# The way into an attention pass: batch 0 alone in line, context projected in the tail of the layer before, eight banks

### Which function is being tuned?

```python
x = x + tanh(g_xattn[0]) * L0_xattn(layernorm(x), ctx)          # self-contained attention, 16 heads
x = x + tanh(g_ffn[0])   * L0_ffn(layernorm(x))                 # 4 experts of 512, top 2
x = x + tanh(g_xattn[1]) * L1_xattn(ctx, layernorm(x))          # below; this is the pass whose start is changed
x = x + tanh(g_ffn[1])   * L1_ffn(layernorm(x))                 # 8 experts of 341 and a shared one, top 4

def L1_xattn(ctx, latents):                                     # ctx: 64 rows, latents: 256 rows of 128, per batch
    ctx, latents = layer_norm(ctx), layer_norm(latents)
    q = latents @ Wq                                            # 512 wide: 8 heads of 64
    k, v = split(concat([ctx, latents]) @ Wkv)                  # 320 keys
    q, k = l2norm(q) * q_scale, l2norm(k) * k_scale             # per head
    attn = softmax(where(mask, q @ k.T * 8, -max))
    return layer_norm((attn @ v) @ Wo)
```

### What does the change do?

- Rows, transposes and `kv_hi`/`kv_lo` of batch 0 are made first and alone; those of batch 1 follow after the first scores. `lat32` is computed by VectorE from a second transposed copy in another bank, where ScalarE did it.
- The context's projection stands before the last two down products of expert layer 0, its square and norm in the tail of the layer.
- `START` has k before q and v, no work of batch 1, and a bank of its own for nearly every piece. Keys of batch 0 are scaled by VectorE from PSUM, in halves, with no copy by ScalarE ahead. All four squares come before the copies.
- k of batch 1 (2 tiles) moves to the ramp, q, its turns and v of batch 1 into slots 0 to 3.
- Four low parts of the next weights are made by GpSimd ahead of slot 0 instead of in the slots. Setup of key rows and scales moves into expert layer 0.
- The residual of both expert layers is added by batch, from two banks.

```diff
-        START = [("p", "q", 0), ("p", "q", 1), ("p", "k", 0), ("p", "k", 1), ("tq", 0, 0), ("tq", 0, 2),
-                 ("p", "v", 0), ("p", "v", 1), ("p", "k", 2), ("p", "k", 3), ("tc", 0, 0), ("tk", 0, 0), ("tk", 0, 2)]
-        RAMP = [("p", "q", 2), ("p", "q", 3)]
-
-        BESIDE_SLOT = {0: ([], [("tq", 1, 0), ("tq", 1, 2)]),
-                       1: ([("p", "v", 2), ("p", "v", 3)], [("tk", 1, 0), ("tk", 1, 2)]),
+        START = [("p", "k", 0), ("p", "k", 1), ("p", "q", 0), ("p", "q", 1), ("tc", 0, 0), ("p", "v", 0), ("p", "v", 1),
+                 ("tq", 0, 0), ("tq", 0, 2), ("tk", 0, 0), ("tk", 0, 2)]
+        START_BANK = dict(zip(START, (5, 2, 6, 4, 1, 0, 3, 6, 4, 7, 5)))
+        RAMP = [("p", "k", 2), ("p", "k", 3)]
+
+        BESIDE_SLOT = {0: ([], [("p", "q", 2), ("p", "q", 3)]),
+                       1: ([], [("tq", 1, 0), ("tq", 1, 2)]),
+                       2: ([("tk", 1, 0)], [("tk", 1, 2)]),
+                       3: ([("p", "v", 2), ("p", "v", 3)], []),
                        4: ([], [("o", 0, 0)])}
...
             pool.wait_ge(c_rq, 1)
+            pool.wait_ge(c_kc, 1)
+            pool.wait_ge(c_lo, 1)
...
+            for u in range(W1_IN_L0, W1_IN_L0 + W1_IN_START):
+                if u == W1_IN_L0 + 2:
+                    pool.wait_ge(c_rq, 2)
+                w1_lo_part(u)
...
                 for v in range(L.units):
                     if L.down_slot(v) >= L.units:
+                        if L is L0 and v >= L.units - 2:
+                            c_context(v - L.units + 2)
                         down(v)
...
             def pass_c():
-                pe.wait_ge(c_xn, 1)
-                for t in range(TILES):
-                    mm = pe.transpose(bank[7][:, t * P:(t + 1) * P], xn[:, t, :], eye[:, :])
-                mm.then_inc(c_t, 1)
-                keep_clock_up(1)
+                turn_rows(0)
+                keep_clock_up(1, parts=2, to=2)
                 pe.wait_ge(c_hi, 1)
-                for w in START:
+                for w in START[:2]:
+                    c_work(w)
+                pe.wait_ge(c_lo, 1)
+                for _, _, t in START[:2]:
+                    pe.matmul(bank_of(("p", "k", t))[:, :], kv_lo[:, t * P:(t + 1) * P], wa_hi[:, INNER:2 * INNER],
+                              start=False, stop=True).then_inc(c_proj, 1)
+                for w in START[2:]:
                     c_work(w)
                 c_scores(0, 0)
+                turn_rows(1)
                 c_scores(0, 1)
-                for t in range(2):
-                    c_work(RAMP[t])
-                    c_scores(1, t)
+                c_scores(1, 0)
+                c_work(RAMP[0])
+                c_scores(1, 1)
+                c_work(RAMP[1])
...
             ffn(L0, w0_hi, w0_lo, lambda u: pe.wait_ge(w0_lo_made, u + 1))
-            c_context()
-            keep_clock_up(3)
+            keep_clock_up(2, to=1)
             pass_c()
...
             def pass_c():
                 c_context_in()
-                c_inputs()
-                act.wait_ge(c_setup, 1)
-                for w in START:
+                c_inputs(0)
+                for w in START[:4]:
+                    c_square(w)
+                for w in (("p", "q", 0), ("p", "q", 1), ("tc", 0, 0), ("tq", 0, 0), ("tq", 0, 2), ("p", "v", 0),
+                          ("tk", 0, 0), ("tk", 0, 2), ("p", "v", 1)):
                     c_work(w)
+                c_inputs(1)
                 c_exps(0, 0)
                 c_exps(0, 1)
...
+            def c_low(b):
+
+                part = slice(b * NT, (b + 1) * NT)
+                if L_BANKS[b] == N_BANKS[b]:
+                    dve.wait_ge(c_hi, b + 1)
+                else:
+                    dve.wait_ge(c_tl, 1)
+                link(dve.tensor_scalar(lat32[:, part], bank[L_BANKS[b]][:, 0:NT], col("ln_l_w"), col("ln_l_b"), ALU.mult,
+                                       ALU.add))
+                dve.wait_ge(c_hi, b + 1)
+                dve.tensor_tensor(kv_lo[:, part], lat32[:, part], kv_hi[:, part].bitcast(F32), ALU.subtract)\
+                   .then_inc(c_lo, 1)
...
+                if b == 0:
+                    for h0 in (0, H1 // 2):
+                        for t in range(2):
+                            ins_ = scaled(k32[:, t, :], bank_of(("p", "k", t))[:, :], sum_at("k", t), h0, h0 + H1 // 2)
+                        ins_.then_inc(c_kn, 1)
+                    for t in (2, 3):
+                        ins_ = dve.tensor_scalar(xn[:, t, :], tile(t), mv[:, t, 0:1], rqb[:, 1, e0 + t - 2:e0 + t - 1],
+                                                 ALU.subtract, ALU.mult)
+                    ins_.then_inc(c_xn, 1)
+                    return
...
             def pass_c():
 
-                dve.wait_ge(S_OF[L0.name].x, NB)
-                row_stats(range(TILES))
-                rows_in(slice(0, TILES), 1.0 + LN_EPS, LN_EPS * LN_EPS).then_inc(c_xn, 1)
-                dve.wait_ge(c_csq, 1)
-                c_sum(0, sq[:, 1, :])
-                c_setup_all()
-                dve.wait_ge(c_lat32, 1)
-                dve.tensor_tensor(kv_lo[:, :], lat32[:, :], kv_hi[:, :].bitcast(F32), ALU.subtract).then_inc(c_lo, 1)
+                residual(L0, 0)
+                dve.wait_ge(S_OF[L0.name].x, 1)
+                row_stats((0, 1))
+                rows_in(slice(0, 2), 1.0 + LN_EPS, LN_EPS * LN_EPS).then_inc(c_xn, 1)
+                residual(L0, 1)
+                c_low(0)
+                dve.wait_ge(S_OF[L0.name].x, 2)
+                row_stats((2, 3))
                 for w in START[:4]:
                     c_work(w)
                 c_norms(0)
-                for w in START[4:]:
-                    c_work(w)
                 c_masked(0, 0)
                 c_masked(0, 1)
+                c_reciprocals(0, 0)
+                c_low(1)
+                c_reciprocals(0, 1)
                 c_masked(1, 0)
-                c_reciprocals(0, 0)
-                c_reciprocals(0, 1)
                 c_masked(1, 1)
```

More of the change, by code:

```diff
@@ L129 @@
 W0_PIECES, WA_PIECES, W1_PIECES = by_units(L0, W0_UNITS), pieces(WA_COLS, WA_COLS // 2), by_units(L1, W1_UNITS)
-W0_EARLY, W0_NEXT, W1_IN_L0 = 10, 2, 5
+W0_EARLY, W0_NEXT, W1_IN_L0, W1_IN_START = 10, 2, 5, 4
 def constants():
@@ L253, in build @@
         h_hi, h_lo = (sb(n, [P, HS_BUFS, TOK], F32R, scope=scope_b) for n in ("h_hi", "h_lo"))
-        acc = sb("acc", [P, TOK], scope=scope_b)
         lg, lgd, gex = (sb(n, [P, TILES, E1], scope=scope_b) for n in ("lg", "lgd", "gex"))
@@ L259, in build @@
         gT = sb("gT", [P, TOK], F32R, scope=scope_b)
+        acc = sb("acc", [P, TOK], scope=scope_b)
         w0_raw, w0_lo, w0_hi = split_weights("w0", L0.cols, scope_b)
@@ L286, in build @@
         kc32, vc32 = (sb(n, [P, INNER], scope=scope_c) for n in ("kc32", "vc32"))
-        key_row = sb("key_row", [P, NB, KEYS], scope=scope_c)
         lat32 = sb("lat32", [P, TOK], scope=scope_c)
@@ L299, in build @@
         ocT = sb("ocT", [P, NB, 4, NT], scope=scope_c)
+        key_row = sb("key_row", [P, NB, KEYS], scope=scope_c)
         yn = sb("yn", [P, 2, P], scope=scope_c)
@@ L349, in build @@
             "c_ctx_values"))
-        c_setup, c_xn, c_t, c_lat32, c_hi, c_lo, c_proj, c_qk, c_sq, c_ss, c_v, c_rq, c_kcn, c_kn, c_turned, c_tq, c_tk = (
+        c_xn, c_t, c_tl, c_hi, c_lo, c_proj, c_qk, c_sq, c_ss, c_v, c_rq, c_kcn, c_kn, c_turned, c_tq, c_tk = (
             sem(n) for n in (
-                "c_setup", "c_rows", "c_rows_turned", "c_lat32", "c_kv_hi", "c_kv_lo", "c_projected", "c_qk_read",
+                "c_rows", "c_rows_turned", "c_rows_turned_too", "c_kv_hi", "c_kv_lo", "c_projected", "c_qk_read",
                 "c_squares", "c_sums", "c_values_read", "c_norms", "c_ctx_keys_normed", "c_keys_normed", "c_qk_turned", "c_qT", "c_kT"))
@@ L371, in build @@
         G_BANKS = (5, X_BANK)
-        START = [("p", "q", 0), ("p", "q", 1), ("p", "k", 0), ("p", "k", 1), ("tq", 0, 0), ("tq", 0, 2),
-                 ("p", "v", 0), ("p", "v", 1), ("p", "k", 2), ("p", "k", 3), ("tc", 0, 0), ("tk", 0, 0), ("tk", 0, 2)]
-        RAMP = [("p", "q", 2), ("p", "q", 3)]
-        BESIDE_SLOT = {0: ([], [("tq", 1, 0), ("tq", 1, 2)]),
-                       1: ([("p", "v", 2), ("p", "v", 3)], [("tk", 1, 0), ("tk", 1, 2)]),
+        Y_TURNED = (X_BANK, 5)
+        C_BANKS = (A_BANKS[L0.units % 2], B_BANKS[(L0.units - 3) % 3])
+        START = [("p", "k", 0), ("p", "k", 1), ("p", "q", 0), ("p", "q", 1), ("tc", 0, 0), ("p", "v", 0), ("p", "v", 1),
[6 more added lines that the diff above has]
+                       3: ([("p", "v", 2), ("p", "v", 3)], []),
                        4: ([], [("o", 0, 0)])}
         END = [("o", 1, 0)]
-        WORK = START + RAMP + [w for both in BESIDE_SLOT.values() for part in both for w in part] + END
+        REST = RAMP + [w for both in BESIDE_SLOT.values() for part in both for w in part] + END
+        WORK = START + REST
         QK_TILES = [w for w in WORK if w[0] == "p" and w[1] != "v"]
```

(172 more changed lines are left out.)

### What did one profiled run look like?

One profiled execution on the slowest core, in us unless ns is written; L12 is line 12 of the kernel. 1 busy time (PEld: TensorE's weight loads), 2 busy tenths in 40 slices (PEclk: granted clock), 3 DMA queues, 4 the chain that ended last, 5 costly groups with the idle time before them and its releaser, 6 DMA issues.

```text
span 226.4 us, 3052 instructions; the slowest of 8 cores (222.5 to 226.4 us)
## 1 busy us (share of the span) xinstructions
PE 188.0 (83%) x929; PEld 131.0 (58%) x929; DVE 141.4 (62%) x410; ACT 129.6 (57%) x277; POOL 120.5 (53%) x129
## 2 busy tenths in 40 slices
PE   0758878879998677877988899679979999999982
PEld 0527646657886433534654575446457788888851
DVE  1776547753656284947696755788577656657541
ACT  3048457966884537869669886640146554554531
POOL 0269332995579600207949998920004856565560
PEclk9995899979999999998899999999999999999996
DMA  5699999300000000000000000000000000000001
GB/s 132 117 283 322 362 310 339 147 0 3 0 0 1 0 1 0 0 0 4 0 0 3 0 0 4 0 0 0 0 3 0 0 1 4 0 0 0 0 0 46
DMA packets 4993, 11.80 MB, mean 52 GB/s; under 512 B 497, under 2 KB 2290, under 8 KB 4850
## 3 DMA queue, kind: packets, MB, share of 16 engines
q1 hardware_dynamic: 4258, 10.07, 14.5%
q0 software_dynamic: 144, 1.18, 1.5%
q10 hardware_dynamic: 576, 0.38, 0.7%
HBM read 11.36 MB, written 0.26 MB: 51 GB/s over the span
## 4 chain that ended last, share of the span: by engine, by line
PE 48%; DVE 18%; ACT 10%; POOL 9%; DMA 6%; issue 5%; SPq 1%; POOLq 1%; DVEq 0%; ACTq 0%
PE bank L660 18%; PE bank L669 10%; DVE sc L1310 4%; DMA w_raw<-in_w 4%; POOL h_lo L463 3%; PE bank L792 3%; PE bank L761 3%; POOL w_lo L450 3%; PE bank L776 2%; ACT sc L997 2%; DMA wA<-in_wA 2%; PE bank L724 2%; PE bank L732 2%; POOL wa_lo L450 2%; PE bank L702 1%
## 5 line engine op out<-in xcount | busy, mean ns | idle before, releaser
L463 POOL TENSOR_TENSOR h_lo<-h,h_hi 128x512 fp32r<-128x512 f32 (+1 forms) x40 | 51.3, 1290 | 47.7 <-ACT h_hi L922 47.7
L450 POOL TENSOR_TENSOR w_lo<-w_raw,w_hi 128x384 fp32r<-128x384 f32 (+1 forms) x40 | 39.2, 1001 | 12.4 <-DVE xn L1183 5.8
L1234 DVE TENSOR_TENSOR h<-act_t,bank 128x512 f32<-128x512 f32 (+1 forms) x38 | 26.0, 688 | 27.8 <-ACT act_t L913 27.8
L913 ACT ACTIVATE act_t<-bank 128x512 f32<-128x512 f32 (+1 forms) x40 | 23.7, 598 | 28.3 <-PE bank L660 28.3
L660 PE MATMUL bank<-xs_hi,w_hi 128*128 128x512 f32 (+1 forms) x80 | 32.1, 401 | 2.8 <-ACT act_t L913 2.3
L660 PE MATMUL bank<-xs_hi,w_lo 128*128 128x512 f32 (+1 forms) x80 | 31.7, 396 | 0.0
L660 PE MATMUL bank<-xs_lo,w_hi 128*128 128x512 f32 (+1 forms) x80 | 31.5, 398 | 0.0
L471 POOL TENSOR_TENSOR sc<-sc,small 128x320 f32<-128x320 f32 x32 | 22.3, 722 | 13.0 <-DVE small L1321 12.4
L1245 DVE TENSOR_TENSOR h<-h,bank 128x512 f32<-128x512 f32 (+1 forms) x38 | 25.8, 687 | 3.7 <-DVE h L1234 0.5
L922 ACT CAST h_hi<-h 128x512 fp32r<-128x512 f32 (+1 forms) x40 | 24.3, 614 | 5.7 <-DVE h L1234 3.7
L997 ACT ACTIVATE sc<-sc,small,rqb 128x320 f32<-128x320 f32 x32 | 20.6, 647 | 8.1 <-DVE small L1314 8.0
(11 more groups left out here) (216 smaller groups left out, 320.1 us busy)
## 6 DMA issues: line engine op xcount, KB each, us to landing
w_raw<-in_w SPq DMA_DIRECT2D x7, 576.0 KB, 18.4
w_raw<-in_w SPq DMA_DIRECT2D x8, 384.0 KB, 10.4
sel<-in_sel POOLq DMA_DIRECT2D x1, 1152.0 KB, 11.2
wa_raw<-in_wa SPq DMA_DIRECT2D x2, 384.0 KB, 15.1
w_raw<-in_w SPq DMA_DIRECT2D x1, 573.0 KB, 20.0
x_res<-in_x SPq DMA_DIRECT2D x2, 128.0 KB, 3.1
wA<-in_wA SPq DMA_DIRECT2D x1, 256.0 KB, 4.3
wo<-in_wo SPq DMA_DIRECT2D x1, 256.0 KB, 14.4
```

The source lines that it names most:

```text
L450: return pool.tensor_tensor(lo[:, at:at + width], raw[:, at:at + width], hi[:, at:at + width].bitcast(F32), ALU.subtract)
L463: pool.tensor_tensor(h_lo[0:w, u % HS_BUFS, :], h32[0:w, u % H_BUFS, :], h_hi[0:w, u % HS_BUFS, :].bitcast(F32), ALU.subtract).then_inc(S. ...
L913: act.activation(act_t[0:w, u % 2, :], bank[A_BANKS[u % 2]][0:w, :], ACT.Silu).then_inc(S.silu, 1)
L1234: ins_ = dve.tensor_tensor(h, a, b, ALU.mult)
```

### How long did it take before?

| | |
|---|---|
| time, median of 3 runs | 229.28 us (227.72 to 229.76) |
| profiled execution, its own time | 228.21 us |
| its span, slowest core (the others from 222.5) | 226.4 us |
| granted TensorE clock, this core (the others to 0.989) | 0.960 |
| PE busy | 188.0 us, 83% of the span |
| DVE busy | 141.4 us, 62% |
| ACT busy | 129.6 us, 57% |
| POOL busy | 120.5 us, 53% |
| chain that ended last, shares | PE 48%, DVE 18%, ACT 10%, POOL 9%, DMA 6%, issue 5% |

### What happened to the run time?

The edit cost 1.6% of the run time.

The change made the kernel slower: 232.12 us (median of 4 runs, 230.82 to 233.27) against 228.63 us before (4 runs, 227.72 to 229.76), a ratio of 1.0165, 95% interval 1.0123 to 1.0207. The span of the profiled execution grew from 226.4 to 231.5 us on the slowest core, and the mean granted clock of the eight cores fell from 0.975 to 0.946. Some executions of every kernel here are slower because the cores of one die get a lower clock; the ratios leave these out, while each median time is over all executions.

The account below looks back on a forecast made before the run. The prediction took latency, one serial chain from expert layer 0's last product to the first scores, as the bound there. It summed 6.3 - 2.0 + 0.2 = 4.5 us saved, so 224.8 us, between 222.0 and 228.3.

Parts of the forecast that it names:

- The way in: From expert layer 0's last product to attention 1's first scores: shortened serial chain brings the scores 6.3 us earlier, near 91.3 us.
- 3.0 were forecast: Up to the first projection: handling two tiles for four saves about 2.3 us, moving `lat` to VectorE 0.68 us.
- 3.3 were forecast: In `START`: without v and k of batch 1 and their squares and copies, the scores come 3.3 us sooner.
- brings nothing by itself: Context's projection in expert layer 0: it was not on the path, so moving it gains nothing by itself.
- The 2.44 us of matmuls: In `START`: v and k of batch 1 were taken to hold the chain for 2.44 us of matmuls.
- The give-back: Ramp and slots: batch 1's moved work costs 2.0 us, as ScalarE is busy and TensorE nearly full there.
- The way to the other side: Batch 1's norms wait for slot 0's q, holding masking; TensorE's clock stays lower: 230.5 us; over 1% slower had chance 0.07.
- the clock of 0.88: In the ramp: TensorE, sparser there, stays longer at a granted clock lower than the 0.88 of before.
- The end: At the very end of the kernel: adding the residual by halves wins 0.2 us.

### Why was the prediction wrong?

The forecast was 4.5 us faster: 6.3 won on the way from expert layer 0 to the first scores of attention 1, 2.0 given back by work of batch 1 that now stands later, 0.2 won at the end. The kernel got 3.5 us slower, 232.12 for 228.63. Below, "the ramp" goes from the first scores to the values of slot 0 (the first of eight attention slots), "the slots" from there to those of slot 3; stage times are medians of the eight cores of a traced execution.

**The main cause.** Two losses in the ramp and in slots 0 to 3 outweighed the gain. The larger is where the pieces of batch 1 were put (q in slot 0, its turns in slot 1, those of k in slot 2, v in slot 3): with them placed as before the change the kernel took 230.09 us, 1.0012 of the time before (0.9973 to 1.0051), and the stretch from expert layer 0's last product to attention 1's end fell from 81.6 to 77.3 us. With TensorE's clock held by spare matmuls (their results never read) in both kernels it fell from 78.4 (79.3 in a second trace) to 74.5. That is 3.9 to 4.8 us. The other is the granted clock. Between 80 and 130 us it was at half for 13.7 to 20.5 us on each core, where before it had been 0 to 3.4 us (twice the missing part of the granted clock, times the length); held up by spare matmuls it gave back 2.3 to 3.2 us of the same whole stretch in one placement and 2.8 in the other. With both repaired the kernel runs at 0.989 of the time before (0.9842 to 0.9939), 227.03 us against 229.32. The rest of the change is a gain, and not only by the held clock: on a core at full clock in both, that stretch takes 74.5 us for 77.7 before. The placement and the idle stretches ate it.

**The way in, forecast 6.3 us, measured 4.1.** Right in mechanism, too large in size. The first scores came 17.1 us behind the last product instead of 21.2. At full clock it is 16.0 against 21.0 (the cores on which no fall of the clock lies there), so 5.0 us are the change's own and 0.9 went to the clock: where TensorE idled 2.68 us ahead of the turn of batch 0's rows, the four small turns took 1.12 us on the slowest core, where four such turns before took 0.67. The 1.3 us between 6.3 and 5.0 are nearly all ahead of the projections: from the last product to `kv_lo` of batch 0 (the low part of its normed rows) it is 7.5 us instead of 9.3, so 1.8 where 3.0 were forecast, and from there to the scores 8.5 instead of 11.7, so 3.2 where 3.3 were forecast. Most of what is missing is, by the trace, a wait that I didn't see: the context's norm was moved ahead of the residual on VectorE, and two of its first operations took 0.97 and 0.94 us on the chain instead of 0.18, while GpSimd was at work. The forecast that moving the context "brings nothing by itself" was wrong in sign: on all eight cores the residual started 1.0 us behind the turned product that it needed. No run isolated this. The 2.44 us of matmuls that the forecast took for work of batch 1 were also misread: six of those nine are v of batch 0. They stay ahead of the scores, but off the path, beside the sums and norms, so the size came out all the same.

**The give-back, forecast 2.0 us, measured 7.9.** This is the step that failed. I priced the moved work of batch 1 by the engines' busy time alone, and put the clock at nothing in the sum. The runs divide the 7.9 us. With the pieces placed as before and the clock held, ramp and slots take 33.8 us against 31.9, a give-back of 1.9. This is near 2.0, but for another placement than the one that was forecast, so the match is in part luck. The other 6.0 are order (37.6 us for 33.8 with the clock held in both, so 3.8, of which a spare matmul that only the first had in slot 2 may be 0.2) and clock (39.8 for 37.6, so 2.2). Of the order I had looked at how full the stages are, not at who works beside whom. In the kernel before, v's projections stand in slot 1 and run while VectorE norms batch 1; moved to slot 3 they leave TensorE idle there (on one core at full clock it is busy 7.52 of 10.90 us from slot 0's to slot 1's values, with v back 7.25 of 8.20) and cost 1.3 us where it is full. q in slot 0 puts its squares and sums ahead of that norm, and so ahead of the turns of k and the scores of slot 4. That VectorE's two sums alone were to blame fell: with only these moved behind the masking of slot 2's scores, the kernel took 234.4 us, and TensorE idled 2.80 us a little later. How much is v's and how much q's no run isolated.

**The way to the other side** that the prediction named was 230.5 us: batch 1's norm waiting for q in slot 0 and holding VectorE's masking, and TensorE longer at the lower clock. In the main that is what happened, and the chance of 0.07 on it was far too small. Two things in it were off. The masking was held by q's sums, but with that hold taken away nothing was won. And the clock of 0.88 that it took as the state of the ramp before was that of the slowest core alone: in the same 14 us the other seven had 1.00, and the change brought all eight to 0.74 to 0.88. The second could be read beforehand, from the windows of all cores.

**The end, forecast 0.2 us, measured 0.7.** From attention 1's end to the span's end it is 71.8 us before and 71.1 after. The residual by halves in expert layer 1 may be the reason; no run isolated it.

**A cost that wasn't in the sum.** The setup of key rows and scales stands at the start of expert layer 0 now, beside GpSimd's work: `xs_lo` begins 3.1 us behind the start of the last rows' step on VectorE instead of 2.5, on all eight cores. The layer's last product ends at 76.3 us instead of 75.8 (medians), which with the other terms makes up about the 3.5 us; but further traces with the same setup have 75.4 to 76.6, so that this 0.5 us is the setup's is not shown.

### What carries over to other kernels?

When work is taken out of a serial stretch, ask of each place where it goes which wait it fills there and which wait it had filled in its old place. Busy shares can't answer that; the release at the end of each idle stretch can. On TensorE a wait can cost twice, once as itself and once as the matmuls behind it at half clock (here 1.12 us for 0.67), so price a shortened, sparser stretch with the clock it may get, and look at all cores, since the same program's cores differ in which stretch the clock falls. Spare matmuls into a free bank tell how much of a loss is clock (here 2.3 to 3.2 us) and how much remains as order.

### What did the runs show of the hardware?

The granted clock of the kernel after fell behind 2.68 us without a matmul (109.8 to 112.45 us), and between 97 and 99 us on every core, behind a stretch in which TensorE was never idle for long but, on the slowest core, busy 2.12 of 4 us. Its windows there:

```profile
94.00:96.00 2.00, 1.18 (x7) 0.57 (x7) 1.20 (x6) 1.69 (x3) 0.00 (x0) 1.00 0.00 0
96.00:98.00 2.00, 0.94 (x6) 0.46 (x8) 1.20 (x8) 1.44 (x5) 0.00 (x0) 1.00 0.03 8
98.00:100.00 2.00, 1.46 (x6) 0.88 (x7) 1.66 (x6) 1.34 (x4) 1.93 (x3) 0.81 0.00 0
100.00:102.00 2.00, 2.00 (x6) 0.62 (x5) 1.00 (x3) 1.13 (x3) 1.97 (x3) 0.50 0.00 0
```

The Trainium skill, "TensorE: Matmul & The Clock Gate", section "What's actually happening", says that the gated state is the default and activity lifts it, with 1.2 and 2.4 GHz as the two levels; the traces agree: with spare matmuls added, the kernel after had 1.00 on all eight cores from 80 to 111 us, in two traces. One idle stretch doesn't settle it, though. Ahead of the turn of batch 0's rows all eight cores of the kernel after idled 2.68 or 2.69 us; on five the clock fell about the start of the turn and the four small turns took 0.98 to 1.12 us, on three it held and they took 0.66.

Small operations of VectorE stretched to the end of GpSimd's. The context's norm, in the timeline of the kernel after:

```profile
75.12 1.28 POOL L471 TENSOR_TENSOR h_lo<-h,h_hi 128x512 fp32r<-128x512 f32 x1
75.47 0.95 DVE L1119 TENSOR_SCALAR rqb<-ss 128x8 f32<-128x8 f32 x1
...
76.35 1.01 POOL L458 TENSOR_TENSOR w_lo<-w_raw,w_hi 128x384 fp32r<-128x384 f32 x1
76.45 0.93 DVE L1121 TENSOR_SCALAR rqb<-rqb 128x8 int32<-128x8 int32 x1
77.42 0.17 DVE L1124 TENSOR_TENSOR rqb<-rqb 128x8 f32<-128x8 f32 x1
```

Eight elements a row took 0.95 and 0.93 us (0.92 to 0.99 on all eight cores); each ended within 0.1 us of GpSimd's operation, and later, with GpSimd idle, the same step of another norm (L1121, two elements a row) took 0.17. The Trainium skill, "SBUF — State Buffer", section "SBUF: two separate sides", says that the two engines share a port pair, which GpSimd or one of some kinds of VectorE's operations holds for a whole instruction while the other blocks fully; the two ends here agree with that. So a short chain on VectorE may not be short beside GpSimd.
